# Last stage of a post-LN transformer kernel: one GpSimd power for two batches, and both norms applied in the step after

### What does this kernel compute?

```python
def _layernorm(x, axis=-1, eps=1e-05):
    m = jnp.mean(x, axis=axis, keepdims=True)
    v = jnp.var(x, axis=axis, keepdims=True)
    return (x - m) / jnp.sqrt(v + eps)
...
    x = _layernorm(x + _L0_attn_ref(...))     # x is 16 x 512 x 128, float32
    x = _layernorm(x + _L0_ffn_ref(...))
    x = _layernorm(x + _L1_attn_ref(...))     # this is x3 in the kernel
    # _L1_ffn_ref: shared_out + routed_out
    shared_out = _swiglu(x, shared_gate, shared_up, shared_down)   # F = 256
    ...
    x = _layernorm(x + _L1_ffn_ref(...))
```

### Which lines change?

Only odd steps raise variances: one GpSimd power over 128 x 8 values makes the factors of the last two batches. VectorE applies the norm in even steps only, to batch s-4 and then to batch s-3, after the two multiplies. The tiles for the sum and for mean and variance are doubled, those for variance and factor hold both batches. SyncE's program is as it was. In other stages the power reads a part of the longer constant tile.

```diff
@@ finish @@
-        xr = sb("xr", [P, T, W])
+        xr = [sb(f"xr{i}", [P, T, W]) for i in range(2)]
         st = sb("st", [P, T, 6])
-        mv = sb("mv", [P, T, 2])
-        ve = sb("ve", [P, T])
-        rstd = sb("rstd", [P, T])
+        mv = [sb(f"mv{i}", [P, T, 2]) for i in range(2)]
+        ve = sb("ve", [P, 2 * T])
+        rstd = sb("rstd", [P, 2 * T])
@@ gpsimd @@
                 def step(s, on):
-                    if on[2]:
+                    if on[2] and s.par % 2 == 1:
                         b = s.back(2)
                         pool.wait_ge(sem("var_ready"), b.b + 1)
-                        nc.gpsimd.tensor_tensor(rstd[:], ve[:], keep.minus_half[:], ALU.pow).then_inc(sem("rstd_ready"), 1)
+                        nc.gpsimd.tensor_tensor(rstd[:], ve[:], keep.minus_half[:], ALU.pow).then_inc(sem("rstd_ready"), 2)
                     if on[0]:
                         gather(s)
@@ vector @@
-                    if on[3]:
-                        b = s.back(3)
-                        need(dve, sem(f"out{b.par}"), 16 * b.half)
-                        norm_apply(v, xr, y[b.par], mv, sem("rstd_ready"), rstd, b.b + 1, sem("out_ready"))
+                    if on[4] and s.par % 2 == 0:
+                        for b in (s.back(4), s.back(3)):
+                            q = b.par % 2
+                            need(dve, sem(f"out{b.par}"), 16 * b.half)
+                            norm_apply(v, xr[q], y[b.par], mv[q], sem("rstd_ready"), rstd[:, T * q:T * q + T], s.back(3).b + 1, sem("out_ready"))
                     if on[2]:
                         b = s.back(2)
...
-                        v.tensor_tensor(xr[:], y_ps[b.par % 2], part[:], ALU.add).then_inc(sem("y_read"), 1)
+                        q = b.par % 2
+                        v.tensor_tensor(xr[q][:], y_ps[b.par % 2], part[:], ALU.add).then_inc(sem("y_read"), 1)
                         dve.wait_ge(sem("y_read"), b.b + 1)
-                        norm_stats(v, own, xr, st, mv, ve, sem("var_ready"))
+                        norm_stats(v, own, xr[q], st, mv[q], ve[:, T * q:T * q + T], sem("var_ready"))
```

More of the change, by code:

```diff
@@ L647, in back_rstd @@
                     pool.wait_ge(sem("var_ready"), s.b + 1)
-                    nc.gpsimd.tensor_tensor(rstd[:], ve[:], keep.minus_half[:], ALU.pow).then_inc(sem("rstd_ready"), 1)
+                    nc.gpsimd.tensor_tensor(rstd[:], ve[:], keep.minus_half[:, 0:T], ALU.pow).then_inc(sem("rstd_ready"), 1)
                 def route_one(s):
@@ L1402, in tail_power @@
                     pool.wait_ge(sem("var_ready"), s.b + 1)
-                    nc.gpsimd.tensor_tensor(rstd[:], ve[:], keep.minus_half[:], ALU.pow).then_inc(sem("rstd_ready"), 1)
+                    nc.gpsimd.tensor_tensor(rstd[:], ve[:], keep.minus_half[:, 0:T], ALU.pow).then_inc(sem("rstd_ready"), 1)
                 def front_power(s):
                     pool.wait_ge(sem("front_var_ready"), s.b + 1)
-                    nc.gpsimd.tensor_tensor(front_rstd[:], front_ve[:], keep.minus_half[:], ALU.pow).then_inc(sem("front_rstd_ready"), 1)
+                    nc.gpsimd.tensor_tensor(front_rstd[:], front_ve[:], keep.minus_half[:, 0:T], ALU.pow).then_inc(sem("front_rstd_ready"), 1)
                 def scatter(s):
@@ L2247, in program @@
         keep.ones = sb("ones", [P, P])
-        keep.minus_half = sb("minus_half", [P, T])
+        keep.minus_half = sb("minus_half", [P, 2 * T])
         keep.iota = sb("iota", [P, E])
```

### Where does the old version spend its time?

How to read it: one execution, slowest core, us unless ns; L and a number is a source line. 1 busy time by engine, 2 the same in 40 slices (tenths; PEclk the granted TensorE clock), 3 DMA queues, 4 the chain that set the end, 5 groups by cost and what they waited for, 6 DMA issues and landing times. The chain is left out here.

```text
span 2146.7 us, 46886 instructions
## 1 busy us (share of the span) xinstructions
PE 1828.9 (85%) x15436; PEld 947.4 (44%) x15436; DVE 1478.6 (69%) x4610; ACT 1102.8 (51%) x2740; POOL 779.2 (36%) x795
## 2 busy tenths in 40 slices
PE   7788788788648768999999999999999999499896
PEld 6356556556535513333333333333333333266554
DVE  4477877877721167887888888888878877333277
ACT  5555555555313305666666666666666566233221
POOL 0667877887620130222212332113222110100176
PEclk9789989999969958999999999999999999799998
DMA  3244322332549623344334344343343432144333
GB/s 100 89 138 138 114 95 86 112 101 75 177 150 250 183 74 105 86 114 123 108 116 119 86 117 123 101 121 104 103 116 108 114 109 75 42 160 166 113 108 98
DMA packets 147334, 247.67 MB, mean 115 GB/s; under 512 B 20868, under 2 KB 49556, under 8 KB 146596
## 3 DMA queue, kind: packets, MB, share of 16 engines
q1 hardware_dynamic: 138068, 220.80, 33.3%
q0 software_dynamic: 9072, 24.41, 4.2%
HBM read 198.16 MB, written 121.96 MB: 149 GB/s over the span
## 5 line engine op out<-in xcount | busy, mean ns | idle before, releaser
L1821 DVE CUSTOM_DVE_ANT_0 c_sums<-c_s,bias 128x512 f32<-128x512 f32 x1024 | 663.2, 686 | 167.0 <-PE c_s L1458 133.8
L1668 ACT ACTIVATE c_pT<-c_u 128x512 f32<-128x512 f32 x1024 | 555.6, 594 | 355.5 <-PE c_u L1476 353.7
L1476 PE MATMUL c_u<-spread_line,c_pick 128*32 128x512 bf16 x4096 | 316.8, 386 | 27.7 <-DMA spread_line<-tops_d 27.6
L1490 PE MATMUL c_o<-c_pT,c_vst 128*32 128x256 f32 x4096 | 312.0, 381 | 2.2 <-ACT c_pT L1668 0.5
L1458 PE MATMUL c_s<-c_kst,c_qst 64*128 64x512 bf16 x1024 | 245.6, 395 | 29.2 <-DVE c_tops L1821 28.6
L1466 PE MATMUL c_u<-c_qst,c_kst 64*128 64x512 bf16 x1024 | 218.5, 379 | 0.2 <-ACT c_pT L1668 0.2
L547 ACT ACTIVATE v<-a_bank,gain 128x64 f32<-128x64 f32 x768 | 166.1, 342 | 60.5 <-DVE vp L762 60.4
L1414 POOL DMA_INDIRECT zs_d<-c_xs,c_slot x64 | 63.2, 988 | 305.0 <-DVE c_slot L1927 288.5
L1490 PEld LDWEIGHTS c_o<-c_pT,c_vst 128*32 128x32 f32 x4096 | 120.4, 110 | 120.6 <-issue 23.9
L400 PE MATMUL a_bank<-wv,xT 128*128 128x512 f32 x256 | 156.1, 698 | 17.9 <-ACT v L547 14.4
L1476 PEld LDWEIGHTS c_u<-spread_line,c_pick 128*32 128x32 bf16 x4096 | 61.8, 94 | 228.2 <-issue 185.7
(11 more groups left out here) (265 smaller groups left out, 2811.5 us busy)
## 6 DMA issues: line engine op xcount, KB each, us to landing
xs_d<-in_zeros SPq DMA_DIRECT2D x16, 2048.0 KB
zs_d<-in_zeros SPq DMA_DIRECT2D x16, 2048.0 KB, 9.4
spread_line<-tops_d SPq DMA_DIRECT2D x256, 64.0 KB
parts_d<-c_parts SPq DMA_DIRECT2D x32, 384.0 KB, 5.0
c_kst<-parts_d SPq DMA_DIRECT2D x256, 48.0 KB
c_qst<-parts_d SPq DMA_DIRECT2D x256, 48.0 KB
d_w<-in_wd SPq DMA_DIRECT2D x24, 384.0 KB, 3.2
b_w<-in_wb SPq DMA_DIRECT2D x24, 321.0 KB, 4.0
```

What stands on the lines that cost most here:

```text
L1476: mm = nc.tensor.matmul(u_ps[bank_of(n)][ARRAY * k:ARRAY * (k + 1), :].rearrange("k (t q) -> k t q", t=T), pick[:, c, k, :], line[:, G * j ...
L1490: mm = nc.tensor.matmul(o_ps[ARRAY * i:ARRAY * (i + 1), half * 2 * P:(half + 1) * 2 * P], vst[s.par][:, c, f:f + ARRAY], pT[r % 2][:, i, h ...
L1668: nc.scalar.activation(pT[n // G % 2][:, n % G, :], u_ps[bank_of(n)][:], ACT.Exp).then_inc(sem("exp_done"), 1)
L1821: v.tensor_tensor_reduce(sums[n % 2][:], s_ps[bank_of(n)][:], bias, 1.0, -3.0e38, ALU.add, ALU.max, top_s[j % 2][:, k:k + 1]).then_inc(sem ...
```

### How long did it take before?

| | |
|---|---|
| median of three runs | 2153.6 us (2149.97 to 2158.13) |
| profiled execution, its own time | 2148.49 us |
| its span in the profile | 2146.7 us |
| TensorE, VectorE, ScalarE, GpSimd busy | 85%, 69%, 51%, 36% of the span |
| mean granted TensorE clock | 0.938 of full speed |
| last stage | about the last 120 us of the span, from the load of its weights at 2024.22 |

### Faster or slower?

Change in run time: +2.1%.

| | before | after |
|---|---|---|
| median | 2151.79 us (2141.68 to 2158.13, 10 runs) | 2195.52 us (2190.39 to 2202.51, 10 runs) |
| ratio | 1 | 1.0211, 95% interval 1.0188 to 1.0234 |
| profiled execution: span | 2146.7 us | 2206.0 us |
| load of the last stage's weights issued at | 2024.22 us | 2034.45 us |
| last stage, from there to the end | 122.5 us | 171.5 us |

The kernel became slower by 43.7 us, the way that was forecast, but 1.5 us beyond the top of the range. The stages ahead of the last one do the same work in both kernels, and their length varies from profile to profile (here by 10.2 us), so the length of the last stage is the sharper measure: it grew by 49.1 us. The medians show 5.4 us less than that; the profiled execution of the changed kernel, 2207.8 us, was itself longer than all ten timed ones.

A forecast was written before the change was run, and what follows sets the result against it. The prediction took a two-step cycle through SyncE's held odd load and TensorE as the bound: 17.4 us instead of 12.5, 4.9 us more per pair, 29 us over six odd loads. It forecast 2183 us, range 2171 to 2194.

The forecast's parts named there:

- GpSimd bounded the stage before: Last stage before the change: steps repeat every 6.25 us, bound by GpSimd's 1.05 us power and four gathers without free time.
- The saving on GpSimd: Last stage: every second GpSimd power and its gap of about 0.2 us go, eight of them, 9.8 us at most.
- The odd load is held behind the store: SyncE's in-order queue: the odd batch's x3 load waits behind the even batch's store, whose norm is applied a step later.
- The cycle takes 17.4 us a pair: Two steps through VectorE, SyncE and TensorE: the links sum to 17.4 us instead of 12.5, 4.9 us more per pair.
- a risk at the edge of its range: TensorE: idle time may cost clock; named as one reason for a range of 2171 to 2194 us.
- Six odd loads are held: SyncE's queue in the last stage: odd loads 5 to 15 are six, together 29 us.
- The end changes by under 1 us: End of the last stage: the last two norms change the end by under 1 us.
- The strongest way to the other side: Last stage: if TensorE ran far enough ahead to hide the loads, GpSimd would stay the bound, giving 2144 us.

### Why the prediction had the cause right and the size too small

The main cause of the slowdown is the order of SyncE's queue. The store of an even batch stands ahead of the load of x3 for the next odd batch, and with the change the norm that this store waits for is applied one step later. The load, whose own condition was long met, is blocked behind it, and TensorE waits 6.1 to 7.6 us in every pair of steps. The proof is that the kernel before, with only SyncE's wait for the even store moved to the later norm and nothing merged, took 2196.29 us, as the changed kernel with 2195.52 us; and that the changed kernel with both stores issued behind the odd load took 2160.05 us.

Point by point:

1. *GpSimd bounded the stage before.* Right as far as the chain of waits goes, but the bound was shared. With the changed kernel's stores issued behind the odd load, the time stayed 0.49% above before, and the chain ran load, transpose, hidden layer, second multiply, two norms, add, sum, next load, without GpSimd. The same way had no slack before either: from the load at 2062.83 us (transposes at 2065.54, second multiply at 2072.08) to the load at 2075.30 us it took 12.47 us, TensorE waited for the load at both of its ends, and VectorE went from the multiply to the sum without idle time:

```profile
2072.69 1.11 DVE L130 TENSOR_SCALAR e_y<-e_xr,e_mv,e_rstd 128x128 f32<-128x128 f32 x4
2073.71 0.69 DVE L2209 TENSOR_TENSOR e_part<-e_x,e_routed 128x512 f32<-128x512 f32 x1
2074.43 0.69 DVE L2212 TENSOR_TENSOR e_xr<-e_bank,e_part 128x512 f32<-128x512 f32 x1
2075.30 0.34 SPq L2102 DMA_DIRECT2D e_x<-x_d  x1
```

So by these rows relieving GpSimd alone had next to nothing to give. No run did that alone.

2. *The saving on GpSimd: eight powers and their gaps, 9.8 us at most.* Off the path, as said, and over-sized as well. The two powers of 128x4 took 1.04 us each, and the one of 128x8 took 1.67 us, so a pair saves 0.4 us and one gap of 0.2 us, about 0.6 us instead of 1.2 us. The changed kernel's row (GpSimd's timeline):

```profile
2124.73 1.67 POOL L2131 TENSOR_TENSOR e_rstd<-e_ve,minus_half 128x8 f32<-128x8 f32 x1 [7.92 <-DVE e_ve L123]
```

3. *The odd load is held behind the store.* Right, and shown by the two runs named above: holding the even store alone brings the whole loss, issuing both stores behind the odd load takes most of it away. The Trainium skill's page "DMA: Bandwidth & Descriptors", in "Anatomy of one DMA — SWDGE (gpsimd) path", says that the DMA engines do not wait on semaphores and that such a wait happens on the issuing sequencer. That agrees with the trace: SyncE issues the load 0.55 us after the start of the store it was behind (2128.46 and 2129.01 us), though the sum that the load itself waits for had run at 2122.25 us.

4. *The cycle takes 17.4 us a pair, 4.9 us more than before.* This is the step that failed: the pair took 20.46 us on average, 8.0 us more than before. The links were the right ones, and two of them were sized by rows from a TensorE that never waited long and a load whose store had gone 1.33 us ahead:

| link | predicted, us | measured, us |
|---|---|---|
| load issued to first transpose | 2.71 | 3.45 |
| a full TensorE step behind the wait | 5.88 | 8.18 |
| next transpose to second multiply | 6.54 | 6.48 |
| multiply to norm | 0.69 | 0.61 |
| first norm, then to the store | 1.27 | 1.27 |
| store's issue to load's issue | 0.35 | 0.61 |
| sum | 17.4 | 20.6 |

The measured column is one pair. Over the six held loads the first link was 4.41 us once, for batch 5, and 2.98 to 3.45 us in the other five.

The second link is the clock: 0.50 was granted after the wait, and with 7 unread matmuls put into the wait it stayed at 1.00, the step took 5.72 us, and the kernel fell from 2187.72 to 2170.76 us in runs side by side. The prediction named this as a risk at the edge of its range, though the wait itself was already in its sum: two TensorE steps of 5.88 us in a cycle of 17.4 us leave 5.7 us of idle time. The Trainium skill's page "TensorE: Matmul & The Clock Gate", in "HAM oscillation — how this bites in real kernels", tells of a kernel whose waits for DMA made the array start cold on every tile. The granted clock here agrees: 0.50 behind five of the six waits, 0.56 behind the other. The first link, 0.74 us, goes with a load issued right behind a store and a DMA share of 0.55 in that stretch; no run separated the two. With the stores behind the odd load, the even load was issued about 1 us behind the last store and still took 2.98 to 3.40 us.

5. *Six odd loads are held.* Right: those of batches 5, 7 and so on to 15. With the measured pair (8.0 us more than before) the same count gives 48 us, and the last stage grew by 49.1 us.

6. *The end changes by under 1 us.* It cost 2.2 us in the profile, from the load of batch 15 on. Two things lie on the path there, and the profile doesn't split the 2.2 us between them: TensorE's step behind the last wait ran at 0.50 for 4.6 us, and, which the prediction didn't look at, GpSimd's gathers of an odd step stand behind the paired power, so those of the last batch came late. VectorE waited 1.65 us for them, in the timeline of the changed kernel:

```profile
2195.00 0.69 DVE L2210 TENSOR_TENSOR e_part<-e_x,e_routed 128x512 f32<-128x512 f32 x1 [1.65 <-DMA e_routed<-us_d,rows]
```

7. *The strongest way to the other side, 2144 us if the loads were hidden.* It could not have come: with the stores behind the odd load, so that no load waits for a norm, the kernel took 2160.05 us, since the second norm in the even step lengthens the other cycle to 13.9 us, and to 15.8 us where the clock fell.

### What carries over to other kernels?

When work moves to a later step, look at every in-order queue that waits for its result, and at what stands behind that wait: here a store that nobody needs soon held a load that everybody needed. Then close the new cycle link by link, and where the sum itself contains an idle stretch of TensorE like the 5.7 us here, cost the step behind it at the lower clock (8.18 instead of 5.88 us) instead of leaving that to the range. When one engine seems to be the bound, measure the next cycle too; here two of nearly equal length (12.5 us for two steps) hid each other.

### What did the runs show of the hardware?

- GpSimd's power over 128x4 float32 took 1.04 us and over 128x8 1.67 us, so doubling the row added 0.63 us.
- In three profiles (the changed kernel twice, and the kernel before with the even store held) TensorE waited 18 times for a held load, 6.1 to 7.6 us each. The 4.6 us behind the wait were at a granted clock of 0.50 (1.2 GHz) in 17 cases and 0.56 in one. After four shorter waits, with the stores behind the odd load, it went both ways: 2.23 and 2.37 us kept 1.00, 2.62 and 2.65 us were each followed by a pair at 0.89 on average.
- A float32 matmul of 128x512 took 0.86 us. Seven unread ones in each of the six waits were worth 17.0 us in runs side by side, 0.8% of the whole kernel, without bringing the load any earlier.
- The stages ahead of the last one, whose work is the same in all these kernels, ended between 2012.55 and 2040.13 us in the eight profiles, on several chips; that range is more than half of the effect measured. The length of the last stage alone repeated within 0.5 us for the changed kernel (171.5 and 171.2 us) and within 2.4 us with the 7 unread matmuls (158.0 and 155.6 us).
